# Moving the second norm's modulation into the key and query stage, and the query evictions to ScalarE

## Chip, cores and metric

One Trainium2 chip, eight cores. Every core runs the same program on its own share of the tokens and nothing is exchanged. The metric is device time of the slowest core, in microseconds.

## The reference, cut

Four sequences of 256 tokens, width 512, 32 heads of 128.

```python
mod = (silu(c) @ wmod).reshape(B, 6, 1, 512)            # sa, ca, ga, sb, cb, gb
ga, gb = sign * maximum(abs, 0.25)                       # both gates
h = layernorm(x) * (1 + ca) + sa
q, k, v = h @ Wq + bq, h @ Wk + bk, h @ Wv + bv          # 512 -> 4096
q, k = rms_norm(q, gq), rms_norm(k, gk)                  # over all 4096
x = x + ga * (softmax(q k^T / sqrt(128)) v @ Wo + bo)
h = layernorm(x) * (1 + cb) + sb
x = x + gb * (h @ W^T + bias + lora(h))
```

## The kernel before

A core takes one sequence and one half of its queries: keys and values of 256 tokens, queries of 128. The program is written out by hand for each engine, with semaphores; every engine and the one load queue (SP) work strictly in order.

**First norm.** The first shift and scale come from `wmod_early`, four loads; VectorE weighs the rows of the scale with `silu` (`weigh_scale`), TensorE sums over the partitions, ScalarE writes `h`, VectorE splits it in a high and a low part.

**Key and query stage.** 16 pairs of heads. `query_pair(p)` (L777) makes two query heads in a PSUM bank, `key_pair(p)` (L782) two key heads from high and low parts of the weights. ScalarE rounds the key weights (`hi_w`, L311), VectorE takes the remainder (`lo_w`, L492), adds the key bias (`bias_k`, L530), and adds up squares (`add_k`, `add_q`). ScalarE makes the squares of keys (`square_k`, L338) and queries (`square_q`, L331). VectorE evicts the queries with bias and gain (`gain_q`, L538). A bank is used again four pairs later. `load_stream` loads query and key weights in the order q, k of each pair, six slots; up to pair 6 `hi_w` runs one pair ahead, later two. Eight value weight chunks go out in the same queue, from item 9 on.

**Key norms.** The sums of squares give the root (ScalarE, L375), a table load for Exp follows, two roundings of value chunks (`hi_wv`), the copy of the first values (`copy_v`) and of the key scales (`rk`), which VectorE's first maxima (L606) wait for.

**Heads.** A loop over n = 0 to 31. On TensorE: `transposes(n+1)` (L878), `scores(n+3)` (L866), `values(n+6)` (L840, while there are chunks, to n = 25), `weigh(n)` (L888), `project(n-1)` (L896). VectorE: `maxima(n+3)`, `lo_wv(n+7)` (L554), every fourth time a copy of values, `normalise(n+3)`, then what else stands in that loop. ScalarE: `copy_pT(n+1)`, `hi_wv`, `exp(n+3)`, `copy_o(n)` (L402).

**Late modulation.** The four parts ga, gb, sb, cb are loaded one after another into one place (`load_mod2`, 1 MB each) and weighed by VectorE, four operations each (`weigh_mod2`, L625 and L628), in loops 2 to 5, 8 to 11, 14 to 17 and 20 to 23. A gate is summed over the partitions by `sum_gate`; the second norm's shift and scale are turned into columns by `mod2_columns` (L918, eight products of TensorE for each of the two) in loops 25 and 26 and read by `modulation2` (L685). The place in PSUM is one that `transposes(n+3)` writes next, so these wait. The gates multiply the output bias, the feed-forward weights and the LoRA weights in loops 18, 19, 24 and 25.

Of the kernel before, what the change touches and what calls it, by code (L numbers as in the profile page):

```python
# [43 lines left out]
LATE = (GA, GB, SB, CB)  # L44
L_GA, L_GB, L_SB, L_CB = range(4)
# [6 lines left out]
MOD_STEP = [2, 8, 14, 20]  # L52
GATE_STEP = [MOD_STEP[0] + KT, MOD_STEP[1] + KT]
X_BO_STEP = MOD_STEP[2] + KT
GB_STEP = MOD_STEP[3] + KT
MOD2_STEP = GB_STEP + 1
# [13 lines left out]
def adaln_block(nc, x, c_col, wmod_early, wmod_late, wk, wq, wv, wo, vecs, rows, w_ffn, lora_a_t, lora_b_t, lora_w, out):  # L70
    ctx = ExitStack()
    with ctx:
# [25 lines left out]
        gain = sb("gain", [P, H])  # L98
        c_sb = sb("c_sb", [P, KT])
# [32 lines left out]
        mod_acc = early[:, :].rearrange("p (m d) -> p m d", m=4)  # L132
# [21 lines left out]
        mod2_place = [bank[2 + (MOD2_STEP + 1 + m) % 2] for m in range(2)]  # L154
# [10 lines left out]
        mod2_in = sem("mod2_in")  # L165
# [43 lines left out]
        @block.sync  # L209
        def _(sp):  # L210
            def load_mod1(i):
                sp.dma_start(mod_w1[:, i], wmod_early[i]).then_inc(mod1_in[i], 16)

            def load_stream(i):

                j, p = STREAM_ORDER[i]
                if i >= RAW:
                    held, m = STREAM_ORDER[i - RAW]
                    if held == "k" and m:
                        sp.wait_ge(w_lo_done, 2 * m)  # L220
                    elif held == "k":
                        sp.wait_ge(k_mm, 1)
                    else:
                        sp.wait_ge(q_mm, m + 1)
                src = (wq if j == "q" else wk)[p]
                if (j, p) in BY_HEAD:
                    for n in range(2):
                        sp.dma_start(raw_pair[:, i % RAW, n], src[:, n]).then_inc(head_in[p][n], 16)
                else:
                    sp.dma_start(raw_pair[:, i % RAW], src).then_inc(raw_in[i % RAW], 16)  # L230

            def load_wv(c):
                if c < WV_SLOTS:
                    sp.wait_ge(mod1_mm, KT)
                else:
                    sp.wait_ge(wv_lo, c - WV_SLOTS + 1)
                sp.dma_start(raw_chunk[:, c % WV_SLOTS], wv[c // KT, :, c % KT]).then_inc(wv_in[c % WV_SLOTS], 16)

            def load_wo(n):
                after(sp, wo_mm, n - WO_RAW + 1)  # L240
                sp.dma_start(wo_raw[:, n % WO_RAW], wo[n * HD:(n + 1) * HD, :]).then_inc(wo_in[n % WO_RAW], 16)

            def load_mod2(m):
                after(sp, mod2_weighed, KT * m)
                sp.dma_start(mod_w2, wmod_late[m]).then_inc(mod2_in, 16)
# [21 lines left out]
            load_mod2(0)  # L267
            for c in range(WV_SLOTS, WV_SLOTS + LEAD):
                load_wv(c)
            for n in range(H):  # L270
                if n + WV_SLOTS + LEAD < CHUNKS:
                    load_wv(n + WV_SLOTS + LEAD)
                for m in range(1, 4):
                    if n == MOD_STEP[m - 1] + KT - 1:
                        load_mod2(m)
# [22 lines left out]
        def _(act):  # L298
# [34 lines left out]

            def square_k(p):
# [42 lines left out]
            hi_wv(5)  # L377
            hi_wv(6)
# [58 lines left out]
            act.wait_ge(gain_ready, 2)  # L437
# [3 lines left out]
        def _(dve):  # L441
# [36 lines left out]

            def modulation1(i):
# [39 lines left out]
            dve.wait_ge(small_in, 32)  # L519
            nc.vector.tensor_tensor(gain[:, :], vec[:, VEC_GQ, :], vec[:, VEC_GK, :], ALU.mult).then_inc(gain_ready, 1)  # L520
            nc.vector.tensor_scalar(lora_col[:, 1:2], lora_col[:, 0:1], LORA_SCALE, None, ALU.mult).then_inc(gain_ready, 1)

# [27 lines left out]

            def lo_wv(c):
# [4 lines left out]
            gain_q(0)  # L556
# [3 lines left out]
            for p in range(1, PAIRS):  # L560
# [6 lines left out]
                if p + 1 < PAIRS:  # L567
                    gain_q(p)
# [15 lines left out]
            gain_q(PAIRS - 1)  # L584
# [37 lines left out]
            def weigh_mod2(m, k):  # L622
                if k == 0:
                    dve.wait_ge(mod2_in, 16 * (m + 1))
                    ins = nc.vector.tensor_scalar(mod_acc[:, m], mod_w2[:, 0], silu[:, 2, 0:1], None, ALU.mult)  # L625
                else:
                    dve.wait_ge(mod2_weighed, KT * m + k)
                    ins = nc.vector.scalar_tensor_tensor(out=mod_acc[:, m], in0=mod_w2[:, k], scalar=silu[:, 2, k:k + 1],  # L628
                                                         in1=mod_acc[:, m], op0=ALU.mult, op1=ALU.add)
                ins.then_inc(mod2_weighed, 1)  # L630

            def gate_sign(m):
# [4 lines left out]
                nc.vector.scalar_tensor_tensor(out=mod_acc[:, m], in0=gates[:, m], scalar=4.0, in1=gate_place[m],  # L637
                                               op0=ALU.mult, op1=ALU.mult).then_inc(gate_read, 1)

            def gate_size(m):  # L640

                dve.wait_ge(gate_read, m + 1)
                nc.vector.scalar_tensor_tensor(out=gates[:, m], in0=mod_acc[:, m], scalar=2 * LEAST_GATE, in1=gates[:, m],
# [51 lines left out]
            for n in range(H):  # L695
# [4 lines left out]
                for m in (L_GA, L_GB):  # L700
# [6 lines left out]
                for m in range(4):  # L707
                    if MOD_STEP[m] <= n < MOD_STEP[m] + KT:
                        weigh_mod2(m, n - MOD_STEP[m])
                for m in (L_GA, L_GB):  # L710
# [14 lines left out]
                for m in range(2):  # L725
                    if n == MOD2_STEP + m + 1:
# [34 lines left out]
        def _(pe):  # L761
# [106 lines left out]
            def transposes(n):  # L868
                pe.wait_ge(prob_ready, n + 1)
                after(pe, pT_copied, n - 1)  # L870
                for m in (L_GA, L_GB):
# [37 lines left out]
            def sum_gate(m):  # L909
                pe.wait_ge(mod2_weighed, KT * (m + 1))  # L910
                pe.wait_ge(pT_copied, GATE_STEP[m] + 2)
                mm(gate_place[m], ones[:], mod_acc[:, m], start=True, stop=True).then_inc(gate_mm, 1)

            def mod2_columns(m):
                pe.wait_ge(mod2_weighed, 4 * KT)
                pe.wait_ge(pT_copied, MOD2_STEP + m - L_SB + 2)
                for k in range(KT):
                    last = mm(mod2_place[m - L_SB][:, k * P:(k + 1) * P], mod_acc[:, m, k * P:(k + 1) * P], ones[:], start=True, stop=True)  # L918
# [42 lines left out]
            for n in range(H):  # L961
# [9 lines left out]
                for m in (L_GA, L_GB):  # L971
# [8 lines left out]
            for i in range(WARM_TAIL):  # L980
                mm(bank[4][:, 0:D // 2], ident[:], mod_acc[:, 0, 0:D // 2], start=True, stop=True)
# [79 lines left out]
```

## Time and profile before

| | |
|---|---|
| median of 3 runs | 224.48 us (223.9 to 224.55) |
| profiled execution | 224.01 us |
| span of its slowest core, 2 | 222.2 us |
| spans of the eight cores | 220.4 to 222.2 us |
| TensorE matmul, weight load busy | 214.5, 183.3 us |
| VectorE, ScalarE busy | 150.4, 110.8 us |
| loaded | 42.55 MB |

The profile is of one execution. The span is that of one core from its first to its last instruction; the execution takes a little longer than the longest span. Matmuls overlap each other, so the start of the next one says more than the length of one. A wait is idle time of an engine, put down to what ended it.

### The profile page before, as it was taken

The page shows a single profiled execution, that of the slowest core. Times are in us where ns is not written, and L with a number is a line of the kernel's source. Part 1 is how long each engine was busy: PE and PEld are TensorE (multiplying, and loading weights), DVE is VectorE, ACT ScalarE, POOL GpSimd, SP SyncE. Part 2 cuts the span into 40 slices and gives each one's busy share as a digit, 9 for nine tenths or more (in the row PEclk, how much of TensorE's full clock was granted, in tenths as well). Part 3 has the DMA queues.
Part 4 walks back from the last instruction along what each step waited for, and adds up shares of the span by engine and source line. Part 5 has one row for each costly group of instructions (what it writes and reads, how often), then busy time and mean ns, then how long its engine had stood idle before and what let it go on. Part 6 is the DMA issues. An engine that isn't in the chain of part 4 may idle for free.

```text
span 222.2 us, 3976 instructions; the slowest of 8 cores (220.4 to 222.2 us)
## 1 busy us (share of the span) xinstructions
PE 214.5 (97%) x1348; PEld 183.3 (82%) x1348; DVE 150.4 (68%) x396; ACT 110.8 (50%) x253; POOL 0.9 (0%) x8
## 2 busy tenths in 40 slices
PE   6989999999999999999999999999999999997985
PEld 6979999999999999997877767676777777784865
DVE  1766856777768779837766865876868876755551
ACT  5024445553644455543965744665666665535420
POOL 1000000000000000000000000000000000000000
PEclk9999999999999999999999999999999999999999
DMA  5999898998996991097136799959644832332001
GB/s 101 294 310 357 233 313 302 254 279 287 227 336 229 293 297 75 3 220 252 47 111 171 185 220 288 316 164 329 204 102 167 305 77 69 94 94 66 31 0 47
DMA packets 17011, 43.07 MB, mean 194 GB/s; under 512 B 2144, under 2 KB 2656, under 8 KB 16352
## 3 DMA queue, kind: packets, MB, share of 16 engines
q1 hardware_dynamic: 16704, 42.74, 64.3%
q8 instruction: 11, 0.18, 0.3%
q10 hardware_dynamic: 288, 0.08, 0.2%
q14 instruction: 8, 0.07, 0.1%
HBM read 42.55 MB, written 0.26 MB: 193 GB/s over the span
## 4 chain that ended last, share of the span: by engine, by line
PE 78%; DMA 10%; DVE 5%; ACT 2%; issue 2%; SPq 2%; DVEq 0%; ACTq 0%
PE bank L782 19%; PE bank L840 15%; PE bank L777 13%; PE bank L896 9%; PE bank L866 5%; DMA w_raw<-wmod_late 5%; PE bank L888 5%; DMA wv_raw<-wmod_early 5%; PE bank L878 3%; PE bank L990 2%; PE bank L808 2%; PE bank L929 1%; DVE work L606 1%; PE bank L903 1%; PE bank L918 1%
## 5 line engine op out<-in xcount | busy, mean ns | idle before, releaser
L840 PE MATMUL bank<-w_hi,hcat 128*128 128x512 f32 x128 | 45.2, 434 | 0.5 <-DVE v L620 0.4
L782 PE MATMUL bank<-hcat,w_hi 128*128 128x256 f32 x240 | 44.8, 287 | 0.0
L782 PEld LDWEIGHTS bank<-hcat,w_hi 128*128 128x128 f32 x240 | 37.2, 191 | 0.0
L782 PE MATMUL bank<-hcat,w_lo 128*128 128x256 f32 x120 | 33.9, 283 | 0.0
L777 PE MATMUL bank<-h,w_raw 128*128 128x128 f32 x256 | 31.2, 275 | 0.0
L896 PE MATMUL bank<-wo_raw,oT 128*128 128x512 f32 x58 | 29.8, 595 | 0.4 <-ACT oT L402 0.4
L777 PEld LDWEIGHTS bank<-h,w_raw 128*128 128x128 f32 x256 | 30.1, 192 | 0.1
L840 PEld LDWEIGHTS bank<-w_hi,hcat 128*128 128x128 f32 x128 | 23.8, 189 | 5.6 <-DVE v L620 0.9
L606 DVE CUSTOM_DVE_ANT_0 work<-bank,rk 128x256 f32<-128x256 f32 x32 | 13.5, 423 | 18.6 <-PE bank L866 17.5
L396 ACT ACTIVATE work<-bank 128x256 f32<-128x256 f32 x32 | 12.3, 383 | 26.1 <-PE bank L878 26.1
L840 PE MATMUL bank<-w_lo,hcat 128*128 128x512 f32 x64 | 25.2, 394 | 0.0
L390 ACT ACTIVATE work<-work,negmax,rms 128x256 f32<-128x256 f32 x32 | 19.2, 600 | 11.0 <-DVE negmax L609 10.7
L782 PEld LDWEIGHTS bank<-hcat,w_lo 128*128 128x128 f32 x120 | 22.9, 191 | 0.0
L311 ACT ACTIVATE w_hi<-w_raw 128x1024 fp32r<-128x1024 f32 x14 | 14.8, 1058 | 14.8 <-issue 14.7
L554 DVE TENSOR_TENSOR w_lo<-wv_raw,w_hi 128x512 fp32r<-128x512 f32 x32 | 21.8, 684 | 0.4 <-ACT w_hi L347 0.4
L878 PEld LDWEIGHTS bank<-ident,work 128*128 128x128 f32 x64 | 8.6, 141 | 16.3 <-issue 11.0
L888 PEld LDWEIGHTS bank<-work,v 128*128 128x128 f32 x128 | 19.1, 190 | 2.8 <-issue 0.5
L888 PE MATMUL bank<-work,v 128*128 128x128 f32 x128 | 19.5, 274 | 0.3 <-ACT oT L402 0.3
L347 ACT ACTIVATE w_hi<-wv_raw 128x512 fp32r<-128x512 f32 x32 | 19.6, 624 | 0.0
L492 DVE TENSOR_TENSOR w_lo<-w_raw,w_hi 128x1024 fp32r<-128x1024 f32 x14 | 17.1, 1222 | 3.6 <-ACT w_hi L311 3.6
L866 PE MATMUL bank<-kT,qT 128*128 128x256 f32 x64 | 18.9, 380 | 0.0
L338 ACT ACTIVATE work<-kT 128x512 f32<-128x512 f32 x15 | 9.4, 627 | 15.5 <-DVE kT L530 15.5
(136 smaller groups left out, 277.1 us busy)
## 6 DMA issues: line engine op xcount, KB each, us to landing
w_raw<-wq SPq DMA_DIRECT2D x16, 512.0 KB, 6.2
wv_raw<-wv SPq DMA_DIRECT2D x32, 256.0 KB, 7.0
wo_raw<-wo SPq DMA_DIRECT2D x32, 256.0 KB, 3.8
w_raw<-wk SPq DMA_DIRECT2D x14, 512.0 KB, 6.7
w_raw<-wmod_late SPq DMA_DIRECT2D x4, 1024.0 KB, 7.3
wv_raw<-wmod_early SPq DMA_DIRECT2D x4, 512.0 KB, 8.7
w_raw<-wk SPq DMA_DIRECT2D x4, 256.0 KB, 12.8
w_raw<-w_ffn SPq DMA_DIRECT2D x1, 1024.0 KB, 8.2
```

Source lines behind the costliest of these rows:

```text
L347: nc.scalar.activation(hi_chunk[:, c % WV_SLOTS], raw_chunk[:, c % WV_SLOTS], ACT.Copy).then_inc(wv_hi, 1)
L390: nc.scalar.activation(prob[n % PROBS], scaled[n % 2], ACT.Exp, scale=rms[:, 4, 0:1], bias=negmax[:, n % 2:n % 2 + 1], accum_out=rowsum[:, ...
L492: nc.vector.tensor_tensor(lo_pair[:, p % SPLIT], raw_pair[:, SLOT["k", p]], hi_pair[:, p % SPLIT].bitcast(F32), ALU.subtract).then_inc(w_l ...
L554: nc.vector.tensor_tensor(lo_chunk[:, s], raw_chunk[:, s], hi_chunk[:, s].bitcast(F32), ALU.subtract).then_inc(wv_lo, 1)
L606: nc.vector.tensor_tensor_reduce(scaled[i], s_bank[i][:, 0:S], rk[:, :], 1.0, LOWEST, ALU.mult, ALU.max, rowmax[:, i:i + 1]).then_inc(max_ ...
L777: return mm(q_place(n), raw_pair[:, SLOT["q", n // 2], n % 2, k, :], h[:, k, 0:OWN], start=k == 0, stop=k == KT - 1)
L782: last = mm(k_place(n), lhs[:, s, n % 2, k, :], hcat[:, k, rhs], start=k == 0 and i == 0, stop=k == KT - 1 and i == 2)
L840: last = mm(v_bank[t][:, :], hcat[:, k, lhs], rhs[:, s], start=k == 0 and i == 0, stop=k == KT - 1 and i == 2)
L866: mm(s_bank[n % 2][:, 0:S], qT[:, n], kT[:, n], start=True, stop=True).then_inc(s_mm, 1)
L878: last = nc.tensor.transpose(t_bank[n % 2][:, k * P:(k + 1) * P], prob[n % PROBS][:, k * P:(k + 1) * P], ident[:])
L888: last = mm(o_place(n), v[:, n // HPG, k, n % HPG * HD:(n % HPG + 1) * HD], pT[n % 2][:, k, :], start=k == 0, stop=k == TT - 1)
L896: mm(sum_bank[:, :], oT[:, n % 2], wo_raw[:, n % WO_RAW], start=n == 0, stop=n == GATED_WO - 1).then_inc(wo_mm, 1)
```

## The change

The order of the late parts becomes sb, cb, ga, gb. The first two are loaded during the key and query stage, after items 10 and 14 of the stream, into groups 4, 5 and 2, 3 of the values' tile, which hold nothing yet, and weighed by VectorE in pairs 5 to 8 and 9 to 12; their sums lie in group 6. The first value chunks go out from item 17 on. Their columns are made in loops 1 and 2 in place of 25 and 26. The two gates keep their loops, 2 to 5 and 8 to 11; what they multiply moves to loops 14 to 17. `gain_q` becomes an activation of ScalarE with scale `gain` and bias `gained`, the product of gain and query bias, which three short operations of VectorE prepare ahead of the first modulation's weighing; it follows `square_q` of its pair, the last pair's stands between `hi_wv(5)` and `hi_wv(6)`.

```diff
-LATE = (GA, GB, SB, CB)
+LATE = (SB, CB, GA, GB)
+EARLY_MODS = 2
-MOD_STEP = [2, 8, 14, 20]
-GATE_STEP = [MOD_STEP[0] + KT, MOD_STEP[1] + KT]
-X_BO_STEP = MOD_STEP[2] + KT
-GB_STEP = MOD_STEP[3] + KT
-MOD2_STEP = GB_STEP + 1
+MOD_PAIR = [5, 9]
+MOD_ITEM = [10, 14]
+FIRST_WV = 17
+MOD_STEP = [2, 8]
+GATE_STEP = [step + KT for step in MOD_STEP]
+MOD2_STEP = [1, 2]
+X_BO_STEP = 14
+GB_STEP = 16
...
-        mod_acc = early[:, :].rearrange("p (m d) -> p m d", m=4)
+        mod_stage = [v[:, g:g + 2].rearrange("p g t w -> p (g t) w") for g in (4, 2)]
+        mod_acc = [v[:, 6, 0], v[:, 6, 1], early[:, 0:D], early[:, D:2 * D]]
...
             for i in range(4, STREAM):
                 load_stream(i)
-                if i >= STREAM // 4 and i % 2 and i // 2 - STREAM // 8 < WV_SLOTS:
-                    load_wv(i // 2 - STREAM // 8)
+                if i in MOD_ITEM:
+                    load_mod2(MOD_ITEM.index(i))
+                if i >= FIRST_WV and i % 2:
+                    load_wv((i - FIRST_WV) // 2)
...
+            def gain_q(p):
+                act.wait_ge(gain_ready, 2)
+                for n in (2 * p, 2 * p + 1):
+                    nc.scalar.activation(qT[:, n], q_place(n), ACT.Identity, scale=gain[:, n:n + 1],
+                                         bias=gained[:, n:n + 1]).then_inc(q_ready, 1)
...
             hi_head(3)
+            gain_q(0)
...
                     square_q(p)
+                    gain_q(p)
...
             hi_wv(5)
+            gain_q(PAIRS - 1)
             hi_wv(6)
...
+            dve.wait_ge(small_in, 32)
+            nc.vector.tensor_tensor(gain[:, :], vec[:, VEC_GQ, :], vec[:, VEC_GK, :], ALU.mult).then_inc(gain_ready, 1)
+            dve.wait_ge(gain_ready, 1)
+            nc.vector.tensor_tensor(gained[:, :], gain[:, :], vec[:, VEC_BQ, :], ALU.mult).then_inc(gain_ready, 1)
...
-            def gain_q(p):
-                dve.wait_ge(q_squared, 2 * p + 2)
-                dve.wait_ge(gain_ready, 1)
-                for n in (2 * p, 2 * p + 1):
-                    nc.vector.tensor_scalar(qT[:, n], q_place(n), vec[:, VEC_BQ, n:n + 1], gain[:, n:n + 1],
-                                            ALU.add, ALU.mult).then_inc(q_ready, 1)
...
-                if p + 1 < PAIRS:
-                    gain_q(p)
+                for m, first in enumerate(MOD_PAIR):
+                    if first <= p < first + KT:
+                        weigh_mod2(m, p - first)
...
                 for m in range(2):
-                    if n == MOD2_STEP + m + 1:
+                    if n == MOD2_STEP[m] + 1:
                         modulation2(m)
...
                 for m in range(2):
-                    if n == MOD2_STEP + m + 3:
+                    if n == MOD2_STEP[m] + 3:
                         pe.wait_ge(mod2_ready, m + 1)
...
+                if n == 0:
+                    pe.wait_ge(q_ready, H)
...
-                for m in (L_SB, L_CB):
-                    if n == MOD2_STEP + m - L_SB:
+                for m in range(2):
+                    if n == MOD2_STEP[m]:
                         mod2_columns(m)
```

## Rows read from the trace of the kernel before

**Rows 1.** Span and granted clock of two cores.
```profile
core 2: 222.2 us, clock 1.000
...
core 5: 220.8 us, clock 1.000
```
**Rows 2.** Busy time by stretch, core 2; last three columns: clock, DMA share, GB/s.
```profile
16.40:22.40 6.00, 6.00 (x39) 5.59 (x39) 3.94 (x16) 2.38 (x5) 0.00 (x0) 1.00 0.98 349
...
38.00:47.30 9.30, 9.30 (x82) 9.30 (x82) 7.19 (x11) 5.46 (x9) 0.00 (x0) 1.00 0.98 280
...
108.40:125.00 16.60, 16.60 (x82) 12.42 (x80) 12.09 (x39) 11.08 (x30) 0.00 (x0) 1.00 0.41 116
```
**Rows 3.** Chain of waits, core 2, around the key norms: start, us, what.
```profile
99.01 1.04 ACT w_hi L347 x2
...
102.77 0.96 PE bank L840 x3
```
**Rows 4.** Chain of waits, core 2, the last heads.
```profile
194.94 0.89 PE bank L918 x8
195.83 0.22 PE bank L878 x2
...
197.79 0.89 PE bank L918 x8
...
201.41 0.17 DVE mod L685
...
201.72 0.41 PE bank L878 x2
202.12 0.45 PE bank L866 x2
...
204.35 0.68 PE bank L888 x4
```
**Rows 5.** Timelines of VectorE and TensorE, core 2, around 121 us.
```profile
120.79 0.75 DVE L628 SCALAR_TENSOR_TENSOR early<-w_raw,silu,early 128x512 f32<-128x512 f32 x1
...
121.43 0.38 PE L878 MATMUL bank<-ident,work 128*128 128x128 f32 x2
```
**Rows 6.** ScalarE by line, core 2: busy us, mean ns of one, idle before.
```profile
L331 ACT ACTIVATE work<-bank,vec 128x128 f32<-128x128 f32 x28 | 8.7, 362 | 3.4 <-PE bank L777 3.3
...
L434 ACT ACTIVATE wv_raw<-bank,mod 128x128 f32<-128x128 f32 x2 | 0.8, 454 | 0.3 <-PE bank L984 0.3
```
**Rows 7.** Timeline of ScalarE and VectorE, core 2, pairs 1 to 3.
```profile
25.78 1.23 DVE L492 TENSOR_TENSOR w_lo<-w_raw,w_hi 128x1024 fp32r<-128x1024 f32 x1 [0.20 <-ACT w_hi L311]
...
28.71 0.62 ACT L331 ACTIVATE work<-bank,vec 128x128 f32<-128x128 f32 x2 [0.36 <-PE bank L777]
...
32.38 0.63 ACT L338 ACTIVATE work<-kT 128x512 f32<-128x512 f32 x1 [2.10 <-DVE kT L530]
```
**Rows 8.** Chain of waits, core 2, key products of pairs 2 and 7.
```profile
28.67 2.87 PE bank L782 x24
...
51.97 2.87 PE bank L782 x24
```
**Rows 9.** Timeline of ScalarE, rounding of pair 7's key weights, cores 2 and 5.
```profile
45.23 1.06 ACT L311 ACTIVATE w_hi<-w_raw 128x1024 fp32r<-128x1024 f32 x1 [0.97 <-issue]
...
47.23 1.06 ACT L311 ACTIVATE w_hi<-w_raw 128x1024 fp32r<-128x1024 f32 x1 [3.90 <-issue]
```
**Rows 10.** Core 2, two issues on SP, and their size and us to landing.
```profile
29.07 0.43 SPq L230 DMA_DIRECT2D w_raw<-wk  x1
29.55 0.43 SPq L237 DMA_DIRECT2D wv_raw<-wv  x1
...
w_raw<-wk SPq DMA_DIRECT2D x1, 512.0 KB, 7.2
...
wv_raw<-wv SPq DMA_DIRECT2D x1, 256.0 KB, 8.7
```
**Rows 11.** Chain of waits, core 5, key products of pair 7.
```profile
51.04 2.87 PE bank L782 x24
```

More of the change, by code:

```diff
@@ L43 @@
 SA, CA, GA, SB, CB, GB = range(6)
-LATE = (GA, GB, SB, CB)
-L_GA, L_GB, L_SB, L_CB = range(4)
+LATE = (SB, CB, GA, GB)
+EARLY_MODS = 2
 VEC_BQ, VEC_BK, VEC_BV, VEC_GQ, VEC_GK = range(5)
@@ L98, in adaln_block @@
         gain = sb("gain", [P, H])
+        gained = sb("gained", [P, H])
         c_sb = sb("c_sb", [P, KT])
@@ L153, in adaln_block @@
         gate_place = [t_bank[(step + 1) % 2][:, :] for step in GATE_STEP]
-        mod2_place = [bank[2 + (MOD2_STEP + 1 + m) % 2] for m in range(2)]
+        mod2_place = [t_bank[(step + 1) % 2] for step in MOD2_STEP]
         x1_bank = bank[6:8]
@@ L164, in adaln_block @@
         wo_in = [sem(f"wo_in{i}") for i in range(WO_RAW)]
-        mod2_in = sem("mod2_in")
+        mod2_in = [sem(f"mod2_in{m}") for m in range(4)]
         ffn_in, lora_in, stored = sem("ffn_in"), sem("lora_in"), sem("stored")
@@ L243, in load_mod2 @@
             def load_mod2(m):
-                after(sp, mod2_weighed, KT * m)
-                sp.dma_start(mod_w2, wmod_late[m]).then_inc(mod2_in, 16)
+                if m > EARLY_MODS:
+                    sp.wait_ge(mod2_weighed, KT * m)
+                sp.dma_start(mod_stage[m] if m < EARLY_MODS else mod_w2, wmod_late[m]).then_inc(mod2_in[m], 16)
             sp.dma_start(c_sb[:, :], c_col).then_inc(c_in, 16)
@@ L266, in _ @@
             sp.wait_ge(w_lo_done, H - 2)
-            load_mod2(0)
+            load_mod2(EARLY_MODS)
             for c in range(WV_SLOTS, WV_SLOTS + LEAD):
@@ L272, in _ @@
                     load_wv(n + WV_SLOTS + LEAD)
-                for m in range(1, 4):
-                    if n == MOD_STEP[m - 1] + KT - 1:
-                        load_mod2(m)
+                if n == MOD_STEP[0] + KT - 1:
+                    load_mod2(EARLY_MODS + 1)
                 if n == HPG:
@@ L436, in _ @@
             act.wait_ge(rank_mm, 1)
-            act.wait_ge(gain_ready, 2)
+            act.wait_ge(gain_ready, 3)
             nc.scalar.activation(rankT, rank_bank[:, 0:OWN], ACT.Copy, scale=lora_col[:, 1:2]).then_inc(rank_ready, 1)
@@ L477, in _ @@
                                         ALU.subtract, ALU.mult).then_inc(xn_ready, 1)
+            dve.wait_ge(small_in, 32)
+            nc.vector.tensor_tensor(gain[:, :], vec[:, VEC_GQ, :], vec[:, VEC_GK, :], ALU.mult).then_inc(gain_ready, 1)
+            dve.wait_ge(gain_ready, 1)
+            nc.vector.tensor_tensor(gained[:, :], gain[:, :], vec[:, VEC_BQ, :], ALU.mult).then_inc(gain_ready, 1)
+            nc.vector.tensor_scalar(lora_col[:, 1:2], lora_col[:, 0:1], LORA_SCALE, None, ALU.mult).then_inc(gain_ready, 1)
             def modulation1(i):
@@ L518, in _ @@
                 split_h(k)
-            dve.wait_ge(small_in, 32)
-            nc.vector.tensor_tensor(gain[:, :], vec[:, VEC_GQ, :], vec[:, VEC_GK, :], ALU.mult).then_inc(gain_ready, 1)
-            nc.vector.tensor_scalar(lora_col[:, 1:2], lora_col[:, 0:1], LORA_SCALE, None, ALU.mult).then_inc(gain_ready, 1)
             def bias_k(p):
@@ L549, in add_q, with weigh_mod2 @@
                 nc.vector.tensor_tensor(acc_q, acc_q, squared_q[g % 2], ALU.add).then_inc(q_summed, 1)
+            def weigh_mod2(m, k):
+                staged = mod_stage[m] if m < EARLY_MODS else mod_w2
+                if k == 0:
+                    dve.wait_ge(mod2_in[m], 16)
+                    ins = nc.vector.tensor_scalar(mod_acc[m], staged[:, 0], silu[:, 2, 0:1], None, ALU.mult)
+                else:
+                    dve.wait_ge(mod2_weighed, KT * m + k)
+                    ins = nc.vector.scalar_tensor_tensor(out=mod_acc[m], in0=staged[:, k], scalar=silu[:, 2, k:k + 1],
+                                                         in1=mod_acc[m], op0=ALU.mult, op1=ALU.add)
+                ins.then_inc(mod2_weighed, 1)
             def lo_wv(c):
@@ L554, in lo_wv @@
                 nc.vector.tensor_tensor(lo_chunk[:, s], raw_chunk[:, s], hi_chunk[:, s].bitcast(F32), ALU.subtract).then_inc(wv_lo, 1)
-            gain_q(0)
             bias_k(0)
@@ L583, in _ @@
             lo_wv(3)
-            gain_q(PAIRS - 1)
             lo_wv(4)
@@ L620, in copy_v @@
                 nc.vector.tensor_copy(v[:, g, 1], v_bank[1][:, :]).then_inc(v_copied_dve, 1)
[L622 to L630, printed above, removed]
             def gate_sign(m):
@@ L636, in gate_sign @@
                 dve.wait_ge(gate_part, m + 1)
-                nc.vector.scalar_tensor_tensor(out=mod_acc[:, m], in0=gates[:, m], scalar=4.0, in1=gate_place[m],
+                nc.vector.scalar_tensor_tensor(out=mod_acc[EARLY_MODS + m], in0=gates[:, m], scalar=4.0, in1=gate_place[m],
                                                op0=ALU.mult, op1=ALU.mult).then_inc(gate_read, 1)
@@ L642, in gate_size @@
                 dve.wait_ge(gate_read, m + 1)
-                nc.vector.scalar_tensor_tensor(out=gates[:, m], in0=mod_acc[:, m], scalar=2 * LEAST_GATE, in1=gates[:, m],
+                nc.vector.scalar_tensor_tensor(out=gates[:, m], in0=mod_acc[EARLY_MODS + m], scalar=2 * LEAST_GATE, in1=gates[:, m],
                                                op0=ALU.max, op1=ALU.mult).then_inc(gate_ready, 1)
@@ L699, in _ @@
                     lo_wv(n + LEAD + 1)
-                for m in (L_GA, L_GB):
+                for m in range(2):
                     if n == GATE_STEP[m] + 1:
@@ L706, in _ @@
                     normalise(n + AHEAD)
-                for m in range(4):
+                for m in range(2):
                     if MOD_STEP[m] <= n < MOD_STEP[m] + KT:
-                        weigh_mod2(m, n - MOD_STEP[m])
-                for m in (L_GA, L_GB):
+                        weigh_mod2(EARLY_MODS + m, n - MOD_STEP[m])
+                for m in range(2):
                     if n == GATE_STEP[m] + 1:
@@ L870, in transposes @@
                 after(pe, pT_copied, n - 1)
-                for m in (L_GA, L_GB):
+                for m in range(2):
                     if n == GATE_STEP[m] + 3:
@@ L909, in sum_gate, with mod2_columns @@
             def sum_gate(m):
+                pe.wait_ge(mod2_weighed, KT * (EARLY_MODS + m + 1))
+                pe.wait_ge(pT_copied, GATE_STEP[m] + 2)
+                mm(gate_place[m], ones[:], mod_acc[EARLY_MODS + m], start=True, stop=True).then_inc(gate_mm, 1)
+            def mod2_columns(m):
                 pe.wait_ge(mod2_weighed, KT * (m + 1))
[L911 to L916, printed above, removed]
+                pe.wait_ge(pT_copied, MOD2_STEP[m] + 2)
                 for k in range(KT):
-                    last = mm(mod2_place[m - L_SB][:, k * P:(k + 1) * P], mod_acc[:, m, k * P:(k + 1) * P], ones[:], start=True, stop=True)
+                    last = mm(mod2_place[m][:, k * P:(k + 1) * P], mod_acc[m][:, k * P:(k + 1) * P], ones[:], start=True, stop=True)
                 last.then_inc(mod2_mm, 1)
@@ L970, in _ @@
                     project(n - 1)
-                for m in (L_GA, L_GB):
+                for m in range(2):
                     if n == GATE_STEP[m]:
                         sum_gate(m)
-                for m in (L_SB, L_CB):
-                    if n == MOD2_STEP + m - L_SB:
+                for m in range(2):
+                    if n == MOD2_STEP[m]:
                         mod2_columns(m)
@@ L980, in _ @@
             for i in range(WARM_TAIL):
-                mm(bank[4][:, 0:D // 2], ident[:], mod_acc[:, 0, 0:D // 2], start=True, stop=True)
+                mm(bank[4][:, 0:D // 2], ident[:], early[:, 0:D // 2], start=True, stop=True)
             for k in range(KT):
```

## The prediction

> **What bounds the kernel now.** I read the spans of all cores first: core 2 takes 222.2 us and is the slowest, core 5, which matters below, 220.8, all at full granted clock, 2.4 GHz [rows 1]. The profiled execution took 224.01 us, so 1.8 us lie around that span; the median of the runs is 224.48, 0.47 above the profiled one. Then the busy time by stretch: in the query and key stage and in the heads that follow, TensorE is busy in the whole of each stretch, 9.30 of 9.30 us in two pairs of the one and 16.60 of 16.60 in five heads of the other [rows 2]. So a microsecond taken from another engine is worth something only where TensorE waits, and one added to TensorE there costs all of itself. The chain of waits shows the few places where TensorE does wait: before the fifth value chunk (ending at 102.77 us), where the chain runs through ScalarE and VectorE [rows 3], and in the last heads, where the columns of the second norm's shift and scale are made [rows 4]. The chain also holds a wait for the load of the second gate; that load is issued at the same head after the change, behind the same transfers, and stays.
>
> **The change, step by step.** I number the pieces of the head loop by n: transposes of head n+1, scores of n+3, values, output of n, projection of n-1.
>
> *The end (gain).* Before, loops 25 and 26 each carry eight small products of line 918, 0.89 us a time, and the transposes of loop 28 wait for the second of VectorE's two column copies: line 685 ends at 201.58, the transposes start at 201.72, while the products ended at 197.79 + 0.89 = 198.68 [rows 4]. A loop without values and without these products lasts 1.96 us (195.83 to 197.79). After the change loop 26 can begin at 194.94 and loop 28 at 194.94 + 2 x 1.96 = 198.86, against 201.72: 2.86 us; started from the timeline's slightly earlier marks it is 3.0. I take 2.9. The risk is that such loops fall to another chain: scores, maximum, exponential, copy of the output, next output. That chain took 2.23 us in loop 28 (202.12 to 204.35), and in that time TensorE has one loop, 1.96, and the next loop's scores, 0.45, to do, 2.41, so it fits, by little. If it does not, 0.3 us a loop are lost.
>
> *The same products earlier (loss).* They now stand in loops 1 and 2. TensorE is full there, five loops in 16.60 us, 3.3 each [rows 2], so both are paid in full: 2 x 0.89 = 1.78 us.
>
> *A new wait in loop 4 (loss).* The transposes of loop 4 must wait for the second column copy, which VectorE does at the end of its loop 3, behind the fourth-part weighing. In a loop like it VectorE's weighing ends at 120.79 + 0.75 = 121.54, when TensorE's next loop has begun at 121.43 [rows 5]. The copy adds some 0.1 and the handover 0.14 (201.58 to 201.72, rows 4): 0.33 us late. The first copy has no such wait, since loop 2 is 0.89 us longer. Bounds 0 and 0.45.
>
> *The last query pair's eviction (loss).* From the root of the key and query norms the chain is the table load, two roundings of value chunks, the copies of values and of the key scales, then VectorE's two maxima and its copy, then TensorE [rows 3]. The change puts the last pair's two evictions between the two roundings, on that chain, and not into ScalarE's idle time before the root. An eviction has scale and bias per partition: 454 ns by the row of line 434, which is of that form, against 358 to 362 for the square, with a bias alone [rows 6]. A pair of squares lasts 0.62 us [rows 7], so the second starts 0.26 after the first and a pair occupies 0.52; with twice the difference, 0.09, that is 0.70. I take 0.70; bounds 0.52 and 0.91 (two single ones). The Trainium skill (ScalarE: Activation LUTs, Rules for kernel authors) advises VectorE, not ScalarE, for additions and products. By that rule the move can only cost; here the cost is this 0.70 and the next step, and with both left on VectorE the sum would be 1.0 us lower.
>
> *ScalarE and VectorE in the first pairs (loss).* Up to pair 6 a ring runs: VectorE's key bias, ScalarE's squares of keys and queries, its rounding of the next key weights, VectorE's remainder, the next bias. One turn goes from 28.71 to 32.38 plus some 0.55 of the key square's 0.63, 4.2 us, of which up to 0.15 is waiting [rows 7]; the eviction adds 0.70, so 4.75 to 4.9, against (51.97 - 28.67) / 5 = 4.66 us for a pair on TensorE [rows 8]. The reserve at the start: the remainder of pair 2 ends at 25.78 + 1.23 = 27.01, its products start at 28.67 [rows 7, 8], 1.66 us, of which two evictions (pairs 0 and 1 stand together) take 1.4. Four turns then lose 0.4 to 1.0 and the reserve gives back 0.26: 0.1 to 0.7 us. I take 0.3; 0 if the turns overlap more. From pair 6 on the rounding runs two pairs ahead and the ring is open.
>
> *VectorE.* It loses 32 evictions of 0.4 us and gains eight weighings of 0.75 [rows 5] in pairs 5 to 12, two for two, so 0. The gating moved to loops 14 to 17 is two operations on a row of 512 a loop, no longer than a weighing each: at most 1.5 us. In the five heads of rows 2 VectorE is busy 12.09 us, of which four are weighings, so 1.8 a loop are its other work, and 3.3 hold both; loop 17, with a copy, overruns by a few tenths, which the next loop takes up, since maxima run three heads ahead: 0. Three short operations at the start precede the weighing of the first scale. The page's chain begins with the load of those weights, so a core that waits for it hides them; one that does not pays up to about 0.4. I take 0.1.
>
> *Loads.* The two early parts, 1 MB each, are issued between the query and key loads of pairs 5 and 7; the first value chunks go out later. The critical one is the key load of pair 7, with two parts before it in place of three value chunks. On core 2 its rounding starts at 45.23, as it lands, and its products at 51.97 [rows 8, 9]; minus 1.06 and 1.22 for rounding and remainder and 0.2 of handovers, it may land at 49.5. On core 5 it lands at 47.23 [rows 9] and, with products from 51.04 on [rows 11], may at 48.5. Added are 1280 KB, 1.31 MB. By the busiest stretch before, 280 GB/s at a share of 0.98, that is 4.7 us; by the start, where only such loads run, 349 GB/s [rows 2], two parts cost 6.0 us. But a value chunk of 256 KB took 1.98 us, from the landing of the key load before it (29.07 + 7.2) to its own (29.55 + 8.7) [rows 10], so three of them give back up to 5.9. Between 0.1 and 4.7 us later, then; I take the second reading, as it is of the loads that remain: the key weights land in time and the term is 0. The upper bound is rival one.
> The Trainium skill (HBM Reference, Specifications) gives each of two cores that share a memory about 358 GB/s while both stream. The start's 349 agrees, the 280 later does not. By 358 the added bytes would cost 3.7 us, an estimate from that page, core 2's key weights would land at 48.9, in time, and the sum would stay.
>
> **Sum.** -2.9 + 1.78 + 0.33 + 0.70 + 0.30 + 0.10 = +0.31 us: 224.01 + 0.31 = 224.32 for an execution like the profiled one, and 0.47 more at the median of the runs: 224.8. That is 0.14% above 224.48, within the 0.3% (0.67 us) that a measurement of this kernel can tell from no change.
>
> **Rivals.** *One, slower: the key weights of pair 7 (or 8) come late.* At 280 GB/s core 5 gets them at 47.23 + 4.7 = 51.9, 3.4 us after its limit; it ended 1.4 us before core 2, so the end moves by about 2.0; with half of that delay taken up by gaps in the queue, by 0.7 to 1. It decides once a core's delay passes its reserve, 1.3 us on core 5, 4.3 on core 2. For it: the DMA engines' share of 0.98 leaves no room, and in the last pairs the moved value chunks now stand beside the output weights. Against it: the rate of the start. Time: 224.8 + 1.3 = 226.1. *Two, faster: the small losses are covered.* Loop 4 does not wait, the ring keeps up, the evictions take 0.52 and the end gives 3.0: -3.0 + 1.78 + 0.52 = -0.7: 224.01 - 0.7 + 0.47 = 223.8. For it: each of these is a few tenths against a handover that I read to a tenth. *Three, slower: the last heads stay bound by their own chain.* Loops of 2.3 us in place of 1.96 give 1.0 us less: 225.7. For it: the fit of 2.23 into 2.41. Against it: VectorE no longer gates the feed-forward weights there.
>
> **Chances.** Forecast 0.45, rival one 0.26, two 0.19, three 0.10. So faster by over 0.3% 0.19, within 0.45, slower 0.36. The range reaches from 223.5, 0.3 below rival two, to 226.4, above rival one; a wait of 3.4 us on core 2 itself is left out.
>
> **What would show it.** Right: in loops 1 and 2 eight products, 0.89 us a time; line 685's successor releasing the transposes of loop 4; 0.7 us between the two roundings at 99 us, and TensorE's wait after them longer by as much; loops of about 1.96 us from loop 26 on, with no wait for column copies. Wrong: a wait of TensorE for the key remainders between 45 and 62 us, or after 80, longer than 0.5 us (rival one); no waits in pairs 2 to 6 and in loop 4 (rival two); TensorE waiting for the output copies after loop 26 (rival three).

## The result, and the profile after

The changed kernel takes 228.45 us, the median of six runs (227.55 to 229.81), against 224.18 for the kernel before on the same chip: ratio 1.0198, interval 1.0163 to 1.0232. I had forecast 224.8, no change. It is slower by 1.6 to 2.3%, and above my range, which ended at 226.4. Ratios here and below are to the kernel before on the same chip, and leave out executions over 1.5% above the fastest of their kernel or with half of the chip at a lower clock; medians leave out none.

The spans of the profiled execution (228.27 us) come first, as in [rows 1].

```profile
core 0: 221.6 us, clock 1.000
core 1: 224.0 us, clock 1.000
core 2: 224.6 us, clock 0.992
core 3: 221.5 us, clock 1.000
core 4: 221.4 us, clock 1.000
core 5: 225.2 us, clock 1.000
core 6: 223.2 us, clock 1.000
core 7: 226.5 us, clock 0.992
```

Two things are to be seen. Cores 0, 3 and 4 agree, and are about 1 us above their spans before (core 0: 220.4). The others are up to 5 us above these, each by another amount, while the program is the same on all. So there is one loss that every core has, and one that depends on the core. Core 2 lost its part at the start, before any load that the change moved is issued: TensorE waits for the first query weights (idle time and what ended it in brackets), and the granted clock is then 0.50 from 19 to 21 us.

```profile
17.54 3.58 PE L789 MATMUL bank<-h,w_raw 128*128 128x128 f32 x16 [1.68 <-DMA w_raw<-wq]
```

**The loss that depends on the core** has another cause on cores 1, 5, 6 and 7. It shows in TensorE's timeline of core 7. The waits for key remainders are the bracketed ones.

```profile
59.85 1.95 PE L789 MATMUL bank<-h,w_raw 128*128 128x128 f32 x16
62.41 0.48 PE L794 MATMUL bank<-hcat,w_hi 128*128 128x256 f32 x2 [0.61 <-DVE w_lo L516]
...
88.54 0.28 PE L794 MATMUL bank<-hcat,w_lo 128*128 128x256 f32 x1
91.18 0.63 PE L794 MATMUL bank<-hcat,w_hi 128*128 128x256 f32 x2 [2.36 <-DVE w_lo L516]
...
95.62 1.95 PE L789 MATMUL bank<-h,w_raw 128*128 128x128 f32 x16
```

Line 794 is the key products, line 516 the remainder of the key weights. Before, TensorE waited for a remainder once on all eight cores after pair 3, 0.48 us on core 1. Now cores 1, 5, 6 and 7 wait at 53 to 68 us (0.4 to 0.6) and again at 89 to 91 us (0.6 to 2.4). The chain of waits of core 7 leads from the products back to the load:

```profile
48.13 6.73 DMA w_raw<-wk
...
59.88 1.07 ACT w_hi L319
...
61.04 1.24 DVE w_lo L516
...
62.41 3.11 PE bank L794 x24
...
76.66 7.50 DMA w_raw<-wk
...
91.18 3.89 PE bank L794 x18
```

The chain cuts the transfers off where other work of ScalarE lies beside them; the list of loads gives the full time from issue to landing. For the key load issued at 48.13 it is 11.7 us on core 7 (first line), and for the same load before, issued at 46.93, 6.1 us (second line):

```profile
w_raw<-wk SPq DMA_DIRECT2D x1, 512.0 KB, 11.7
...
w_raw<-wk SPq DMA_DIRECT2D x1, 512.0 KB, 6.1
```

So it was issued 1.2 us later and landed 6.8 us later, at 59.8, as the rounding on line 319 starts. The last key load, issued at 76.66, takes 11.9 us to land and took 5.5 before. The busy time by stretch of core 7 says why (last three columns: granted clock, DMA share, GB/s):

```profile
48.00:65.00 17.00, 16.39 (x141) 16.23 (x139) 10.73 (x15) 10.28 (x22) 0.00 (x0) 1.00 0.99 297
65.00:80.00 15.00, 15.00 (x131) 15.00 (x130) 10.07 (x15) 8.44 (x20) 0.00 (x0) 1.00 1.00 288
80.00:91.00 11.00, 8.82 (x76) 8.61 (x74) 6.64 (x10) 6.10 (x15) 0.00 (x0) 1.00 0.81 242
...
92.00:94.00 2.00, 2.00 (x12) 2.00 (x11) 2.00 (x4) 0.56 (x2) 0.00 (x0) 0.50 0.06 16
```

The DMA engines are busy all the time from 48 to 80 us, at 288 to 297 GB/s: 256 KB take 0.9 us there. From 80 to 91 us their share is still 0.81; before it was 0.32 on this core:

```profile
80.00:91.00 11.00, 11.00 (x96) 11.00 (x96) 9.60 (x18) 5.78 (x11) 0.00 (x0) 1.00 0.32 91
```

The row from 92 to 94 us is the second price of the long wait: after 2.36 us without work the granted clock of core 7 is half, 1.2 GHz, and the 24 key products from 91.18 to 95.62 take 4.44 us in place of 2.87. Core 5 waited 2.21 us at the same place and kept its clock.

**The loss on every core** is read from core 0, where no product waits for a key remainder after pair 3. Its chain of waits:

```profile
33.22 3.11 PE bank L794 x24
...
38.12 2.95 PE bank L794 x24
...
52.35 2.87 PE bank L794 x24
...
99.48 0.61 ACT w_hi L362
100.09 0.69 ACT qT L346 x2
100.79 0.52 ACT w_hi L362
...
104.03 0.96 PE bank L852 x3
...
112.84 0.89 PE bank L932 x8
...
117.07 0.89 PE bank L932 x8
...
120.51 0.74 DVE early L570
121.26 0.08 DVE mod L697
...
121.47 0.41 PE bank L890 x2
...
197.65 0.43 PE bank L878 x2
...
199.61 0.43 PE bank L878 x2
...
201.64 0.45 PE bank L878 x2
...
203.86 0.68 PE bank L902 x4
```

Key products of pairs 3 to 6 last 2.95 to 3.11 us in place of the 2.87 of [rows 8] and of 52.35 here: the ring. The two evictions stand between the two roundings, 0.69 us [rows 3 had them back to back]. The products of line 932 stand in two loops, 0.89 us a time. The transposes at 121.47 follow VectorE's column copy (line 697), which stands behind a weighing (line 570). The last loops take about 2 us (1.96 from 197.65 to 199.61), where [rows 4] has loop 28 waiting for line 685.

For the table below each core's span, in the one profiled execution of its kernel, is divided at two rows of TensorE's timeline: *pairs* runs from the start of the first query products to the end of the last (core 0 of the changed kernel: 16.21 to 90.67 + 1.95, 76.41 us), *heads* from there to the first product of the attention part (line 938). The smallest of eight cores is the undisturbed stage, the largest shows what single cores lose.

```
kernel                      ratio [interval]           pairs, 8 cores    heads, 8 cores
before                      1                          75.41 to 76.63    115.49 to 116.56
changed                     1.0198 [1.0163, 1.0232]    76.35 to 81.26    115.43 to 115.63
evictions only              1.0063 [1.0019, 1.0107]    76.31 to 76.72    116.20 to 117.01
weighing only               1.0153 [1.0109, 1.0196]    75.41 to 80.32    114.68 to 115.79
light loads                 1.0075 [1.0040, 1.0111]    76.30 to 76.47    115.55 to 116.23
quarters                    1.0100 [1.0061, 1.0140]    76.30 to 77.99    115.51 to 116.44
whole parts, rest later     1.0013 [0.9973, 1.0053]    76.34 to 77.68    115.39 to 115.94
output weights behind       1.0068 [1.0039, 1.0097]    76.32 to 78.09    115.35 to 116.29
quarters, last pair VectorE 1.0033 [0.9999, 1.0067]    76.31 to 77.49    114.85 to 116.54
quarters, VectorE           1.0002 [0.9964, 1.0039]    75.41 to 76.30    114.72 to 116.84
quarters, mixed             0.9987 [0.9951, 1.0023]    75.41 to 76.45    114.85 to 116.06
mixed, gate early           0.9949 [0.9914, 0.9983]    75.43 to 76.73    114.29 to 114.58
the same, columns in gap    0.9915 [0.9884, 0.9945]    75.42 to 79.29    113.62 to 114.17
```

So the changed kernel loses 0.9 us in the pairs of every core and up to 4.9 more on single ones (81.26 - 76.35), and its heads take what the best core's took before.

### The profile page after: what moved, and what is told of

It reads as the page before. It is cut to its first block, busy times and chain, and to the rows that moved or that the text cites. A ratio compares the mean times of both kernels' runs of the same rounds, so it can differ in the third digit from the quotient of the medians.

```text
span 226.5 us, 3962 instructions; the slowest of 8 cores (221.4 to 226.5 us)
## 1 busy us (share of the span) xinstructions
PE 215.5 (95%) x1348; PEld 184.3 (81%) x1348; DVE 139.4 (62%) x365; ACT 120.5 (53%) x285; POOL 0.9 (0%) x8
## 4 chain that ended last, share of the span: by engine, by line
PE 67%; DMA 11%; ACT 7%; issue 6%; DVE 6%; SPq 1%; DVEq 0%; ACTq 0%
PE bank L852 17%; PE bank L910 10%; PE bank L794 10%; PE bank L789 6%; DMA w_raw<-wk 6%; PE bank L878 6%; PE bank L902 6%; DMA wv_raw<-wmod_early 5%; PE bank L890 3%; ACT w_hi L319 2%; ACT qT L346 2%; DVE w_lo L516 2%; PE bank L1004 2%; PE bank L820 2%; PE bank L943 1%
## 5 line engine op out<-in xcount | busy, mean ns | idle before, releaser
L794 PE MATMUL bank<-hcat,w_hi 128*128 128x256 f32 x240 | 46.4, 294 | 3.3 <-DVE w_lo L516 3.3
L794 PEld LDWEIGHTS bank<-hcat,w_hi 128*128 128x128 f32 x240 | 38.4, 197 | 3.9 <-issue 3.8
L794 PE MATMUL bank<-hcat,w_lo 128*128 128x256 f32 x120 | 34.6, 288 | 0.0
L794 PEld LDWEIGHTS bank<-hcat,w_lo 128*128 128x128 f32 x120 | 23.7, 197 | 0.0
L420 ACT ACTIVATE oT<-bank,vec 128x128 f32<-128x128 f32 x32 | 11.7, 364 | 9.0 <-PE bank L902 9.0
```

The lines of the kernel that those rows point to most:

```text
L794: last = mm(k_place(n), lhs[:, s, n % 2, k, :], hcat[:, k, rhs], start=k == 0 and i == 0, stop=k == KT - 1 and i == 2)
```

## Experiments

**One half: the evictions only.** The kernel before, with gain_q on ScalarE at the places of the changed kernel.

```diff
-                for n in (2 * p, 2 * p + 1):
-                    nc.vector.tensor_scalar(qT[:, n], q_place(n), ...
+                for n in (2 * p, 2 * p + 1):
+                    nc.scalar.activation(qT[:, n], q_place(n), ACT.Identity, ...
```

> The kernel before with one half of the change: ScalarE evicts the queries, the second norm's scale and shift stay where they were. Theory L (the early loads make key weights late, the evictions only cost what core 0 of the changed kernel shows: 0.9 us in pairs 2 to 6 and 0.8 at the last pair): 224.2 + 1.7 = 225.9 us, TensorE nowhere waits over 0.5 us for key remainders after pair 3. Theory E (the longer turn on ScalarE frees the weight buffers later, and that makes the loads late): 227 us or more, with such waits on several cores.

Measured: 225.46 us. After pair 3 no core waits for a remainder; the pairs take 76.3 to 76.7 us and the heads 0.7 more than before. Theory L holds: by the ratio it is 1.4 us over the kernel before on this chip (223.65), where I gave 1.7.

**The other half: the weighing only.** The changed kernel with gain_q on VectorE as before.

> The other half: loads, weighing and products of the scale and shift early as in the changed kernel, the queries evicted on VectorE as before. Theory L: the key weights are still late, 228.4 - 1.7 = 226.7 us. Theory E: no late key weights, 224.2 - 3.0 + 2.1 + 0.2 = 223.5 us. If VectorE overflows in pairs 5 to 12 (evictions and weighings together), waits for remainders in all cores alike, in pairs 6 to 13.

Measured: 226.98 us, by the ratio 3.4 over the kernel before, where theory L gave 2.5. The longest wait for a remainder is 2.0 us again, on core 0, whose pairs take 80.32; the other cores take 75.4 to 76.1. So the late loads need no eviction on ScalarE, and theory E falls. Where nothing is late the heads are 0.8 us shorter than before, 114.7: the end less the other terms, as worked out.

**Light loads.** A quarter of the early bytes, everything else in place.

```diff
-                sp.dma_start(mod_stage[m] if m < EARLY_MODS else mod_w2, wmod_late[m]).then_inc(mod2_in[m], 16)
+                if m < EARLY_MODS:
+                    sp.dma_start(mod_stage[m][:, 0:1], wmod_late[m][:, 0:1]).then_inc(mod2_in[m], 16)
+                else:
+                    sp.dma_start(mod_w2, wmod_late[m]).then_inc(mod2_in[m], 16)
```

> The changed kernel, but each early load brings only its first quarter (256 KB), and all four weighings of a part read that quarter; the order of all instructions is the same and the scale and shift are not those of the reference. Theory L: the slow cores vanish, 224.2 + 1.1 (what core 0 of the changed kernel loses) = 225.3 us. Theory E: unchanged, 228.4 us.

Measured: a median of 227.0 us, so neither theory's number came. Five of the ten executions took 224.4 to 226.3 us; these alone make the ratio, 1.0075. The other five took 227.8 to 229.6, each with one core at least at 226.0 to 227.8, where the kernel before stayed under 226.9 in 49 executions on this chip. The profile is of the fastest execution: there all eight cores are within 221.3 and 222.5 us, and none waits for a remainder after pair 3. So with a quarter of the early bytes there are executions without the loss of single cores, but half of them still have one, and no profile shows where it lies. That the early bytes alone are that loss is not shown; the value chunks and the output weights stand at their changed places here too, and the next runs move those.

**Quarters.** The same bytes elsewhere: a call of load_piece brings 256 KB, and the last lines stand behind the loop over the stream.

```diff
-                if i in MOD_ITEM:
-                    load_mod2(MOD_ITEM.index(i))
+                if FIRST_MOD <= i < FIRST_WV and i % 2:
+                    load_piece((i - FIRST_MOD) // 2)
...
-FIRST_WV = 17
+FIRST_MOD, FIRST_WV = 9, 25
...
-                if i >= STREAM - WO_RAW:
-                    load_wo(i - STREAM + WO_RAW)
+            for n in range(WO_RAW):
+                load_wo(n)
```

> The changed kernel with the same bytes in another order: the early parts come in quarters of 256 KB at items 9, 11, ... 23, where the kernel before had its value chunks, and are weighed from pair 7 on; the value chunks follow from item 25, the first output weights and the two rows behind the whole stream. Theory L: no late key weights, 225.3 us; if it is the sum of bytes and not their place, 226 to 228. Theory E: 228.4 us.

Measured: 226.09 us. The late key weights are gone, as theory L has it, but by its ratio it is 2.2 us over the kernel before, where theory L gave 1.1: in the profiled execution the slowest cores lose at the start (core 0 waits 2.2 us for the first modulation weights), which this edit doesn't touch, and some lose in the heads.

**Whole parts, and output weights behind.** Which bytes are it? The first kernel has the parts whole, at items 10 and 14, and moves only what comes after them; the second leaves the value chunks at item 17 and moves the first output weights alone.

> As the run with quarters, but the early parts come whole, 1 MB each, at items 10 and 14 as in the changed kernel, and are weighed from pairs 5 and 9; the value chunks from item 25 and the output weights behind the stream stay. If the burst of 1 MB ahead of a key load is what makes it late: waits for key remainders between 45 and 62 us on some cores and none after 75 us, 227 us. If only the sum of bytes up to the last pairs matters: no such waits, 226.1 us as with quarters.

> The changed kernel with one edit: the first four output weights are loaded behind the query and key stream in place of among its last loads; early parts and value chunks stay where they are. If the value chunks right behind the early parts make the key weights of pair 9 late, and the output weights those of the last pairs: waits for key remainders remain around 60 us and go around 90 us, 227 us. If the output weights hold all: no such waits, 225.3 us. If the value chunks hold both: 228.4 us, waits at both places.

Measured: 224.75 and 226.09 us. Both readings of the first were off: whole parts alone cost little (waits of 0.3 to 1.2 us at 44 to 53 us on cores 0, 1 and 3), so it is not the burst; and the kernel isn't slower than quarters. The DMA engines have room again; core 3 of the first kernel, which waits the longest there, in the stretches that had a DMA share of 0.99 and 1.00 above:

```profile
48.00:65.00 17.00, 17.00 (x147) 16.97 (x147) 13.83 (x19) 11.32 (x24) 0.00 (x0) 1.00 0.82 246
65.00:80.00 15.00, 15.00 (x131) 15.00 (x130) 9.96 (x13) 8.85 (x18) 0.00 (x0) 1.00 0.93 242
```

With the value chunks at item 17 the waits around 62 us are back:

```profile
61.85 0.47 PE L794 MATMUL bank<-hcat,w_hi 128*128 128x256 f32 x2 [0.32 <-DVE w_lo L516]
80.97 0.47 PE L794 MATMUL bank<-hcat,w_hi 128*128 128x256 f32 x2 [0.17 <-DVE w_lo L516]
89.24 0.47 PE L794 MATMUL bank<-hcat,w_hi 128*128 128x256 f32 x2 [0.51 <-DVE w_lo L516]
```

This is core 2 of the second kernel, with cores 1 (0.5 us at 63.3), 3 and 4 (0.7 and 0.8 us at 62 and 63) alike; around 90 us the longest wait is now 0.5 us, not 2.4. The second kernel came out about 1 us under the 227 that I gave that reading. So two places add up: the value chunks from item 17 on follow the early parts without a rest for the queue, and the output weights among the last loads meet the moved value chunks. By the ratios, moving the output weights away takes 1.0198 to 1.0068; moving the value chunks too gives 1.0013, a further step whose intervals overlap. The waits are of one profiled execution a kernel. Why quarters came out 0.9% above whole parts their profiles don't show, but for the start; it stays open.

**The evictions, place by place.** All in quarters: the last pair on VectorE; all on VectorE; ScalarE for pairs 7 to 14 only.

> The loads in quarters; the last query pair alone goes back to VectorE, the others stay on ScalarE. If the eviction between the two roundings costs what I read, TensorE's wait before the fifth value chunk falls from 1.1 to 0.4 us and the time by 0.7 against the run with quarters, 226.1 - 0.7 = 225.4 us (1.2 above the kernel before less the noise of the start). If another chain sets that wait, 226.1 us as there.

> The loads in quarters as in the run before, and all queries evicted on VectorE as in the kernel before: the early weighing alone, with its loads where they hurt least. By the terms read so far (end -3.0, products in loops 1 and 2 +1.8, loop 4 +0.3, nothing else): 0.9 us below the kernel before, 223.3 us. Theory V (VectorE has no room for evictions and weighings in the same pairs, so that the move to ScalarE was needed): waits for key remainders in pairs 7 to 14 on all cores, 224.5 us or more.

> The loads in quarters; ScalarE evicts only pairs 7 to 14, where its roundings run two pairs ahead, VectorE the others. If ScalarE's evictions cost only while the ring is closed (up to pair 6) and at the last pair: no losses in the pairs, 223.3 us, as with all on VectorE. If they cost wherever they stand, 0.1 us a pair more: 224 us.

Measured: 225.22, 224.34 and 223.89 us. By the ratios the first is 1.5 us faster than quarters, where I gave 0.7; quarters' loss at the start may be part of that. With the last pair alone on VectorE, TensorE's wait before the fifth value chunk is 0.5 us, not 1.1, and the chain of core 4 has the two roundings back to back again:

```profile
99.70 1.04 ACT w_hi L368 x2
100.75 0.48 ACT v L408
...
103.55 0.96 PE bank L868 x3
```

With the first pairs on VectorE too, the pairs fall from 76.3 to 75.4 us. That holds for both other kernels: on ScalarE the evictions cost nothing while its roundings run two pairs ahead, and VectorE has room for evictions and weighings together, so theory V falls. But both are 0.6 to 1.0 us slower than I expected, and the table says where: the heads vary from 114.7 to 116.8. VectorE there waits for the second gate's weights; core 4 with all on VectorE:

```profile
141.86 0.49 DVE L570 TENSOR_SCALAR early<-w_raw,silu 128x512 f32<-128x512 f32 x1 [3.68 <-DMA w_raw<-wmod_late]
```

**The gate early, and the columns in the gap.** The mixed kernel, whose second gate now has room of its own (`GATE_LOAD` is 1); then the shift's products moved to where TensorE waits.

```diff
-                    sp.wait_ge(mod2_weighed, KT * m)
-                sp.dma_start(mod_w2, wmod_late[m]).then_inc(mod2_in[m], 16)
+                    sp.wait_ge(mod2_weighed, KT)
+                sp.dma_start(mod_stage[0] if m > EARLY_MODS else mod_w2, wmod_late[m]).then_inc(mod2_in[m], 16)
...
-                if n == MOD_STEP[0] + KT - 1:
+                if n == GATE_LOAD:
                     load_mod2(EARLY_MODS + 1)
...
             first_values(1, 3)
+            mod2_columns(0)
             values(4)
```

> The mixed kernel (quarters; ScalarE evicts pairs 7 to 14 only), and two more edits: the second gate's weights go to the staging room in the values, which is free by then, and are loaded at head 1 in place of head 5; VectorE makes the column copies ahead of the weighing of its loop. If the residue of the mixed kernel lies in the heads (VectorE waits 1.5 to 3.4 us for that load, and from the end of the last queries to the attention part it takes 115.0 to 116.1 us where the best core needs 114.7): 114.4 us there on all cores, no wait for that load and none in loop 4, 1.4 us below the kernel before, 222.8 by 224.2. If only the start of the slowest core counts: 223.9, as the mixed kernel.

> The kernel of the run with the gate early, and the shift's products stand where TensorE waits before the fifth value chunk (0.44 us), no longer in loop 1. If that wait covers half of them: 0.4 us less, 222.4 us. If the copy that ends the wait comes later by as much: no change, 222.8 us.

Measured: 223.22 and 222.44 us; the first is 0.4 above what I expected. Its heads take 114.3 to 114.6 us on all cores, and VectorE's wait for the gate and TensorE's in loop 4 are gone. With the columns in the gap its chain on core 4 holds TensorE alone:

```profile
100.25 1.38 PE bank L879 x6
101.63 0.89 PE bank L959 x8
102.52 1.38 PE bank L879 x6
```

The heads fall by 0.4 to 0.7 us more, where about 0.4 was expected. This kernel beats both the kernel before and the changed one: 0.85% below the kernel before (0.55 to 1.16) and, by the two ratios, 2.8% below the changed one, an estimate, as the two did not run side by side.

## Why the prediction was wrong, step by step

- **The end (gain), -2.9: right.** From the end of projection 24 to the attention part core 0 took 13.80 us before and takes 10.82: -2.98. Rival three falls with it: the loops last 1.95 to 2.03 us and TensorE waits but 0.3 us, once, for an output copy. (By its own "1.0 us less" that rival would have given 225.8, not 225.7.)
- **The same products earlier, +1.78: right**, twice 0.89.
- **Loop 4, +0.33: right.** Core 0 loses 2.13 us up to loop 4, 0.35 besides the products; with the column copy ahead of the weighing the wait is gone.
- **The last pair's eviction, +0.70: right in mechanism**, 0.78 on core 0, and back by 0.6 when the pair returns to VectorE.
- **The ring, +0.30 in 0 to 0.7: mis-sized, 0.9.** I let the reserve of the remainder take up the two evictions. But VectorE has the remainder ahead of the next key bias, and that bias had no reserve. On core 0 after:

```profile
26.67 1.23 DVE L516 TENSOR_TENSOR w_lo<-w_raw,w_hi 128x1024 fp32r<-128x1024 f32 x1 [2.23 <-ACT w_hi L319]
27.81 0.68 DVE L550 TENSOR_TENSOR kT<-bank,vec 128x512 f32<-128x512 f32 x1
```

  Before, core 0's remainder started at 25.33 and the bias at 26.47, both 1.34 us earlier, 0.28 of it by its earlier start. So 1.06 us of the two evictions' 1.4 went round the ring at once. The turn of 4.75 us after that (31.84 to 36.59 of line 516) was within my estimate.
- **The start, +0.1: not settled.** The median core's first query products start 0.27 us later than before, but cores differ by 1.1 to 1.9 us there in either kernel.
- **Loads, taken as 0: this is the step that failed**, in two places. *The price.* In its words, a value chunk of 256 KB "took 1.98 us", so three of them "give back up to 5.9". That is the time between two landings in a queue that other loads share, not what the chunk costs: on core 0 before, the same interval runs from 0.6 to 2.7 us over the eight chunks, all of one size. At the 288 to 297 GB/s of a full queue a chunk is 0.9 us, so three give back 2.7 and the two parts cost 7.2: an estimate from these rates, close to the prediction's own first reading (4.7 us by 280 GB/s), which it set aside. The key load of pair 7 landed 2.7 us later on core 0 (47.99 for 45.31), within the bounds of 0.1 to 4.7, and 5.6 later on core 7 (49.58 for 44.01), past the upper one. *The place.* The prediction looked at that load alone, and it cost little: only core 6 waits in pair 7, 0.6 us, and the kernel with the whole parts at the same items and only the loads behind them moved is at 1.0013. The loss came from the loads behind, which the sum takes at nothing: cores 5 and 7 wait in pair 9, core 1 in pair 10, and these three and core 6 in the last pair, up to 2.36 us, where the moved chunks meet the output weights. Rival one names that meeting and doesn't price it.
- **The wait for the second gate's load: I said that it stays.** VectorE still waits, up to 2.0 us where it was 2.4, but the heads' spread over the cores fell from 1.1 to 0.2 us. On core 4 that load took 10.1 us to land and now takes 7.5. But that is one execution: all runs that leave this load at its place, light loads and weighing only among them, have 0.6 to 2.1 us of spread, so the small spread isn't shown to come of the change. Core 2, the slowest before, lost 1.1 us in its heads to the best core, which the prediction doesn't count.
- **The Trainium skill (HBM Reference, Specifications)** gives about 358 GB/s to each of two cores that stream; 288 to 314 were measured on cores 0 and 7 of the changed kernel at a DMA share of 0.99 to 1.00 from 48 to 80 us, and the 0.9 us above goes by the measurement. The Trainium skill (ScalarE: Activation LUTs, Rules for kernel authors) advises VectorE for additions and products; the runs agree for the first pairs (76.3 to 75.4 us) and the last (0.6 us), and show no difference for pairs 7 to 14 (1.0002 and 0.9987).

Rival one is what happened in kind, late key loads, but not in its pairs (7 or 8) nor at its price: 4.3 us over the kernel before where it had 1.6 (226.1 by 224.48). That price was loose, too: with half of its delay, 2.35 us, core 5 would be 1.05 us late, less than the 1.4 by which it ended before core 2, so the "0.7 to 1" doesn't follow. Without late loads the measured terms sum to -2.98 + 1.78 + 0.35 + 0.78 + 0.9 + 0.27 = +1.1. The runs nearest to that lie on both sides of it: whole parts, rest later, at +0.3 (-0.6 to 1.2), light loads at +1.7 for the half of the executions that its ratio counts. The late loads on the slowest core make up the rest of the 4.3, 2.6 to 4.0 us.

## What to carry to other kernels

In a queue whose DMA engines are already full (here a share of 0.99 to 1.00 over 32 us) ask of a load moved earlier what it does to every load behind it until the queue has had a rest. Price it by its bytes at the rate measured there, and follow it past the first load that it delays, to the last one that has a limit: here the first cost 0.6 us on one core and the last up to 2.4 on four. A landing interval isn't the price of a load. With eight cores the slowest one counts: a reserve that holds on four cores of eight is no reserve. And in a ring of two engines, each in order, ask for the reserve of every step that the late one stands ahead of.

## What was not expected of the hardware

After 2.36 us without work TensorE's granted clock on core 7 fell to 0.50 for some 3 us, and the wait cost 1.57 us more than itself; core 5 idled 2.21 us at the same place and stayed at 1.00, while core 2's clock fell to 0.50 after a wait of 1.68 us at the start. So the length of the wait alone doesn't order these three. The same program on eight cores at once had key loads that landed 2.7 us late on one core and 5.6 us on another: load reserves are to be read on all cores.
